# Small attention with scores from two 64-row tiles, its key matrix masked out of PSUM, and an earlier fill of the sorted rows

**Profiler page.** How to read it: one execution, slowest core, us unless ns; L and a number is a source line. 1 busy time by engine, 2 the same in 40 slices (tenths; PEclk the granted TensorE clock), 3 DMA queues, 4 the chain that set the end, 5 groups by cost and what they waited for, 6 DMA issues and landing times.

```text
span 1936.1 us, 43280 instructions
## 1 busy us (share of the span) xinstructions
PE 1672.3 (86%) x10551; PEld 1403.8 (73%) x10552; DVE 1337.1 (69%) x3793; ACT 1188.3 (61%) x3430; POOL 1022.8 (53%) x1789
## 2 busy tenths in 40 slices
PE   4999999999999579999999957899999994208887
PEld 2999999999999457766777754677787773208776
DVE  6888888888888757777777755788778875204443
ACT  1666666666666347777777731688888882105554
POOL 2455555555554314444444420677777771575555
PEclk8999999999999769999999978799999996559999
DMA  6000000000000550000000000000000003113330
GB/s 200 2 0 0 0 0 0 0 0 0 0 0 1 105 61 1 1 0 0 0 0 0 1 6 0 1 12 11 11 11 11 11 11 98 39 30 48 49 45 17
DMA packets 53836, 37.85 MB, mean 20 GB/s; under 512 B 10496, under 2 KB 49564, under 8 KB 53556
## 3 DMA queue, kind: packets, MB, share of 16 engines
q1 hardware_dynamic: 41508, 30.99, 6.7%
q0 software_dynamic: 12272, 6.22, 2.3%
HBM read 22.00 MB, written 17.86 MB: 21 GB/s over the span
## 4 chain that ended last, share of the span: by engine, by line
PE 49%; issue 11%; DVE 11%; POOLq 10%; DVEq 6%; POOL 6%; ACT 4%; ACTq 1%; DMA 1%; SPq 1%
PE bank L288 19%; PE bank L1525 6%; PE bank L1549 6%; PE bank L1517 6%; PE bank L1557 3%; DVE parts L1120 3%; ACT bank L1360 3%; POOL sorted_x L677 2%; POOLq L537 2%; POOLq L646 2%; DVEq L1283 2%; POOLq L667 1%; POOLq L644 1%; DVEq L1288 1%; DVE arena L1104 1%
## 5 line engine op out<-in xcount | busy, mean ns | idle before, releaser
L288 PE MATMUL bank<-parts 128*128 128x512 f32 x2304 | 596.2, 404 | 15.9 <-DVE parts L1120 4.0
L288 PEld LDWEIGHTS bank<-parts 128*128 128x128 f32 x2304 | 415.9, 189 | 141.4 <-DVE parts L1120 61.4
L612 POOL TENSOR_TENSOR parts<-arena,parts 128x512 fp32r<-128x512 f32 x128 | 164.8, 1287 | 223.6 <-ACT parts L1353 223.6
L1360 ACT ACTIVATE bank<-bank,vecT 128x512 f32<-128x512 f32 x256 | 169.5, 662 | 108.7 <-PE bank L288 106.4
L1321 ACT ACTIVATE arena<-bank,small 128x128 f32<-128x128 f32 x512 | 180.3, 378 | 81.2 <-DVE small L1039 81.2
L1418 ACT ACTIVATE arena<-bank,small 128x128 f32<-128x128 f32 x512 | 146.4, 369 | 26.6 <-issue 18.0
L689 POOL DMA_INDIRECT out<-arena x71 | 110.1, 1551 | 82.1 <-DVE arena L1299 78.7
L1131 DVE TENSOR_TENSOR bank<-bank,arena 128x512 f32<-128x512 f32 x128 | 89.3, 698 | 83.5 <-ACT bank L1360 83.5
L1328 ACT ACTIVATE arena<-bank 128x512 f32<-128x512 f32 x128 | 76.5, 598 | 111.2 <-PE bank L288 106.3
L1484 ACT ACTIVATE arena<-bank,arena 128x128 f32<-128x128 f32 x284 | 81.2, 369 | 83.8 <-PE bank L1769 83.8
L1703 PE MATMUL bank<-arena 128*128 128x512 f32 x256 | 125.8, 614 | 3.1 <-DVE arena L1242 2.3
(11 more groups left out here) (339 smaller groups left out, 3837.0 us busy)
## 6 DMA issues: line engine op xcount, KB each, us to landing
sorted_x<-empty SPq DMA_DIRECT2D x1, 4579.5 KB, 35.8
arena<-sorted_x SPq DMA_DIRECT2D x71, 64.5 KB, 1.8
out<-big SPq DMA_DIRECT2D x16, 256.0 KB, 2.3
wide<-ids_rows SPq DMA_DIRECT2D x3, 896.0 KB, 10.6
big<-in_L_ffn_w SPq DMA_DIRECT2D x1, 2048.0 KB, 9.6
con<-in_constants SPq DMA_DIRECT2D x1, 1683.5 KB, 7.1
out<-arena POOLq DMA_INDIRECT x71
sorted_x<-wide,arena POOLq DMA_INDIRECT x64, 2.3
```

The source lines that it names most:

```text
L288: last = eng.matmul(dst, lhs[a], rhs[b], start=start and k == 0, stop=stop and k == 2)
L612: pool.tensor_tensor(hid_lo[:, c % 4], hid[:, (c // 2) % 2], hid_hi[:, c % 4].bitcast(F32), ALU.subtract).then_inc(lo_even, 1)
L1360: act.activation(ring[c % 4][:], ring[c % 4][:], ACT.Gelu, bias=fb1[:, c:c + 1]).then_inc(gelu_done, 1)
```

**Timings so far.**

| what | before |
|---|---|
| time, median of 2 runs (lowest to highest) | 1935.39 us (1934.99 to 1935.79) |
| the profiled execution's own time | 1937.91 us |
| its span | 1936.1 us |
| mean granted TensorE clock | 0.927 |
| busy: PE, PEld, DVE | 1672.3 us (86%), 1403.8 us (73%), 1337.1 us (69%) |
| busy: ACT, POOL | 1188.3 us (61%), 1022.8 us (53%) |

**Computes.**

```python
n = layernorm(h)                     # 128 x 128
q, k, v = n @ wq, n @ wk, n @ wv     # biases added
s = q_head @ k_head.T * 16 ** -0.5   # 8 heads, 128 x 128 each
ctx = softmax(s) @ v_head
x2 = h + ctx @ wo
n3 = layernorm(x2)                   # to the router, and as a row to the routed experts
```

**Change tried.** The key matrix holds four heads side by side, 512 columns. Its rows 0 to 63 belong to heads 0 to 3 and its rows 64 to 127 to heads 4 to 7. VectorE makes it from PSUM in one instruction that adds the bias and applies the mask, into one of two buffers; `kT` is gone. The scores are two matmuls over 64 rows each, one on the lower and one on the upper half of the rows. GpSimd makes no key matrix; it copies `n3` to `named` instead of ScalarE. The fill of `sorted_x` is issued ahead of the feed-forward weights.

```diff
-        "head_of_row": (i[:, None] // DK == np.arange(HEADS)[None, :]) * 1.0,
+        "head_in_half": (i[:, None] // DK % 4 == np.arange(4)[None, :]) * 1.0,
...
-        km, pts2 = room(HEADS, P), room(HEADS, P)
+        km, pts2 = room(2, 4, P), room(HEADS, P)
...
 sync
+            sp.wait_ge(empty_ready, 1)
+            sp.dma_start(sorted_x.rearrange("(p c) d -> p c d", p=P),
+                         empty.unsqueeze(1).broadcast_to([P, tiles, P + 1])).then_inc(emptied, 16)
             sp.wait_ge(f_zeroed, 1)
...
-            sp.wait_ge(empty_ready, 1)
-            sp.dma_start(sorted_x.rearrange("(p c) d -> p c d", p=P),
-                         empty.unsqueeze(1).broadcast_to([P, tiles, P + 1])).then_inc(emptied, 16)
...
 gpsimd
-                if on(j + 1):
-                    wait(pool, d_s, 2 * j + 2)
-                    wait(pool, d_qv, j + 2)
-                    pool.tensor_tensor(km[:, 4:8, :], kT.unsqueeze(1).broadcast_to([P, 4, P]),
-                                       const("head_of_row")[:, 4:8].unsqueeze(2).broadcast_to([P, 4, P]),
-                                       ALU.mult).then_inc(d_km1, 1)
+                if on(j - 6):
+                    wait(pool, d_n3, j - 5)
+                    pool.tensor_copy(named[:, at(j - 6), 0:P], n3[:, par % 2].unsqueeze(1)).then_inc(d_named, 1)
...
 vector
+                if on(j + 1):
+                    wait(dve, d_qkv, j + 2)
+                    dve.scalar_tensor_tensor(km[:, (par + 1) % 2], A[1][:, P:2 * P].unsqueeze(1).broadcast_to([P, 4, P]), bk_col,
+                                             const("head_in_half").unsqueeze(2).broadcast_to([P, 4, P]),
+                                             ALU.add, ALU.mult).then_inc(d_km, 1)
                 if on(j):
                     largest(0)
-                if on(j + 1):
-                    wait(dve, d_s, 2 * j + 1)
-                    wait(dve, d_qv, j + 2)
-
-                    dve.tensor_tensor(km[:, 0:4, :], kT.unsqueeze(1).broadcast_to([P, 4, P]),
-                                      const("head_of_row")[:, 0:4].unsqueeze(2).broadcast_to([P, 4, P]),
-                                      ALU.mult).then_inc(d_km0, 1)
-                if on(j):
                     largest(1)
...
 scalar
                     wait(act, d_s, 2 * j)
-                    wait(act, d_km0, j + 1)
-                    wait(act, d_km1, j + 1)
                     wait(act, d_pv, j - 2)
-                    wait(act, d_qkv, j + 2)
-                    act.activation(kT, A[1][:, P:2 * P], ACT.Identity, bias=bk_col)
+                    wait(act, d_km, j + 2)
...
                     wait(act, d_t3, upto(j + 2, nb + 8), own=True)
+                    wait(act, d_named, j - 6, own=True)
                     wait(act, d_rs3, j - 4, own=True)
-                    act.activation(n3[:, (par + 1) % 2], x2[:, (par - 1) % 2], ACT.Identity, bias=mrc, scale=rsc)
-                    act.activation(named[:, at(j - 5), 0:P], x2[:, (par - 1) % 2].unsqueeze(1), ACT.Identity, bias=mrc, scale=rsc)
-                    act.drain().then_inc(d_n3, 1)
+                    act.activation(n3[:, (par + 1) % 2], x2[:, (par - 1) % 2], ACT.Identity, bias=mrc, scale=rsc).then_inc(d_n3, 1)
...
 tensor
-                    for h, ready in enumerate((d_km0, d_km1)):
-                        wait(pe, ready, j + 1)
+                    for h in range(2):
+                        m = slice(64 * h, 64 * h + 64)
                         wait(pe, d_exp, 2 * j + h - 1)
-                        pe.matmul(C[h][:], qT[:, par % 2], half(km, h), start=True, stop=True).then_inc(d_s, 1)
+                        pe.matmul(C[h][:], qT[m, par % 2], km[m, par % 2].rearrange("p h k -> p (h k)"), start=True,
+                                  stop=True).then_inc(d_s, 1)
```

More of the change, by code:

```diff
@@ L266, in build @@
         c_pe, c_dve, c_act, c_factors = sem("c_pe"), sem("c_dve"), sem("c_act"), sem("c_factors")
-        (d_mv1, d_rs1, d_n2, d_qkv, d_qv, d_km0, d_km1, d_pv, d_ctx, d_x2, d_lg, d_mv3, d_rs3, d_hadd, d_n3) = (
-            sem(f"d_{n}") for n in ("mv1", "rs1", "n2", "qkv", "qv", "km0", "km1", "pv", "ctx", "x2", "lg", "mv3",
+        (d_mv1, d_rs1, d_n2, d_qkv, d_qv, d_km, d_named, d_pv, d_ctx, d_x2, d_lg, d_mv3, d_rs3, d_hadd, d_n3) = (
+            sem(f"d_{n}") for n in ("mv1", "rs1", "n2", "qkv", "qv", "km", "named", "pv", "ctx", "x2", "lg", "mv3",
                                     "rs3", "hadd", "n3"))
@@ L371, in build @@
         qT, n2, x2, n3 = room(2, P), room(2, P), room(2, P), room(2, P)
-        kT, ctxs, bv_all, be2_all = (room(P) for _ in range(4))
+        ctxs, bv_all, be2_all = (room(P) for _ in range(3))
         assert used[0] <= raw_end
```

**Predicted.** The prediction took TensorE to bound the small attention after GpSimd's relief: 6.06 us less 0.2 and 0.48 gives 5.4 us; at 5.45 us, 64 steps save 39 us, giving 1897 us, range 1874 to 1925 us.

**Effect.** Faster: a run takes 1.1% less time than it did.

| what | after |
|---|---|
| time, median of 2 runs (lowest to highest) | 1913.28 us (1913.23 to 1913.34) |
| ratio to before | 0.9886, 95% interval 0.9843 to 0.9928 |
| the profiled execution's own time, its span | 1913.23 us, 1911.4 us |
| mean granted TensorE clock | 0.931 |
| from VectorE's first instruction of phase 3 to its first of phase 4 | 393.9 us (1199.81 to 1593.71); before 415.9 us (1202.55 to 1618.44) |

The kernel is 22.1 us, or 1.1%, faster. Phase 3, the small attention, is 22.0 us shorter, which is the whole of it. The profiled execution before was also 2.5 us slower than the median before.

A forecast was written before the change was run, and what follows sets the result against it.

The forecast's parts named there:

- The prediction's sum for TensorE: TensorE's step in the small attention: 6.06 us less 0.2 us of waiting and 0.48 us of overlap gives 5.4 us.
- a wait of TensorE: In the small attention, the scores' weight load waits for GpSimd's half of the key matrix, 0.2 us a step.
- GpSimd sets the step before, and is relieved: Small attention: GpSimd's 6.06 us a step loses 1.38 us, gains 0.5 us for the copy, and becomes 5.2 us.
- TensorE then sets the step, at 5.4 us: Small attention after the change: TensorE bounds the step at 5.4 us, as GpSimd needs only 5.2 us.
- The overlap is worth 0.48 us a step: Score matmuls: two 64-row tiles partly overlap, taken as 0.48 us a step between bounds of nothing and 0.97 us.
- TensorE without the overlap: TensorE's step in the small attention with only the 0.2 us wait taken off 6.06 us, no overlap counted.
- 64 steps of 0.6 us, 39 us: Small attention: at 5.45 us a step, 64 steps save 0.6 us each, 39 us in all.
- The fill is worth nothing: The fill is waited for only in phase 4, so issuing it earlier gains nothing.
- The slower side: Small attention: no overlap, two mode changes at 0.2 us each, TensorE 6.26 us a step, 1948 us; slower's chance 0.05.

**Why the prediction was right about the direction and the range, and where it was wrong.**

The prediction was 1897 us with a range of 1874 to 1925 us; measured were 1913.3 us against 1935.4 us. The main cause of the gain is that the key matrix is no longer masked in SBUF on GpSimd and VectorE side by side, where the two engines stopped each other. With the score matmuls put back to all 128 rows, so that no row tiles were left, the kernel still took 1917.6 us; with a multiply of 512 columns put back on GpSimd alone, whose result nothing reads, it took 1930.3 us, so that some 16 of the 22 us were given back. ScalarE's relief and VectorE's masking out of PSUM were not tried each by itself.

That the time fell in the range was in part luck. The prediction's sum for TensorE took two terms off the step, 0.48 us for the overlap of the two row tiles and 0.2 us for a wait of TensorE. In the kernel the overlap bought 1.4 us in all; the gain came with the relief, which was to bring only the 0.2 us.

- **GpSimd sets the step before, and is relieved.** The prediction read the chain of waits through GpSimd and took 6.06 us down to 5.2 us for it. The direction was right, and the copy estimated at 0.3 us took 291 ns. But the chain hid a part: GpSimd and VectorE stopped each other, and VectorE, too, waited for no other engine from 1300 to 1400 us of the kernel before, so its own instructions had to get shorter as well. A GpSimd instruction of 217 ns took 650 ns beside VectorE's half of the masking, and VectorE's two normalisations of 340 and 341 ns took 562 and 469 ns beside GpSimd's half. With GpSimd's multiply put back, steps in which it held up no VectorE instruction stayed at 5.78 us, and in a stretch in which a small VectorE instruction took 0.87 to 0.99 us beside it, instead of 0.17 us, four steps took 6.17 us each. The Trainium skill, "SBUF — State Buffer", Who interferes with whom, says that a VectorE instruction with two SBUF inputs contends with GpSimd's reads, and that whichever of VectorE and GpSimd has the shared ports makes the other wait for the whole instruction. The traces agree on the masking: the old one had two SBUF inputs, the new one reads its large input from PSUM, and the GpSimd instruction inside it keeps 0.22 us. They agree on the waiting too: the held-up instructions end within 0.1 us of the end of the large one. The VectorE instructions that GpSimd's multiply held up have one SBUF tile as input, though, not two.
- **TensorE then sets the step, at 5.4 us.** This is the step that failed. VectorE sets it, at 5.76 us. The prediction said that VectorE still writes 512 elements a row and gave it no price, though VectorE had little room: its chain in the changed kernel is nearly all its own instructions, its sequencer and issue time. With the mask cut from 512 to 128 columns the kernel took 1900.0 us, close to the predicted time, and four steps took 5.47 us each, close to the 5.4 us forecast for TensorE; what was missing was that VectorE had to give 0.4 us a step too.
- **The overlap is worth 0.48 us a step.** The size was about right. The scores went from 1.72 us to 1.32 or 1.41 us in two steps of the changed kernel, so 0.3 to 0.4 us, and to 1.06 to 1.41 us, 0.55 us less on average, in four steps with VectorE's mask cut to 128 columns. With both score matmuls on rows 0 to 63, one row tile, they took 1.91 us, and over all 128 rows 1.72 us: in the changed kernel the tiles save some 0.5 to 0.6 us by their overlap and seem to lose 0.2 us to going in and out. The Trainium skill, "TensorEngine Tiling (Array Packing)", Key Properties, says that tiles can load and multiply in parallel and that a change of mode drains the engine; the overlap is measured, and the 0.2 us fits a drain. In the kernel this saving bought only 1.4 us of phase 3, since VectorE held the step. With VectorE's mask cut the tiles were worth 16 us (ratio 0.9805 with them, 0.9888 with all 128 rows).
- **TensorE without the overlap.** The prediction's 6.06 us less 0.2 us of waits gave 5.86 us. With the score matmuls over all 128 rows and the mask cut to 128 columns four steps took 5.73 us each, with TensorE busy 70.00 of 70 us. With the matmuls over all 128 rows alone and the full mask, phase 3 was 1.4 us longer than in the changed kernel. So the relief alone could take the step there, and the tiles were not needed for it.
- **64 steps of 0.6 us, 39 us.** The prediction took 5.45 us a step, slightly above its own sum of 5.4 us. It was 0.33 us a step and 22 us, because VectorE held the step at 5.76 us.
- **The fill is worth nothing.** This held. With the fill put back behind the weights the ratio was 0.9906 (0.9878 to 0.9934), against 0.9886, and its two lowest times, 1913.2 and 1913.6 us, were those of the changed kernel.
- **The slower side.** As its way to a slower time the prediction named tiles that do not overlap and two mode changes of TensorE at 0.2 us each. The tiles do overlap, and the 0.2 us that may be the price of both changes is more than covered by that.

One thing stays open. With both matmuls on one tile the kernel took 1989.5 us, and the longer step explains only 23 us of the 76 us over the changed kernel; the granted clock was 0.87 to 0.96 in that phase. Why it fell there, and not with the matmuls over all 128 rows, where TensorE was also busy 70.00 of 70 us, was not tried.

**What to carry to other kernels.**

When a step is bound on one engine and others have no more idle time than issue gaps, price the step of every engine after the change, also of the one whose work stays the same; here two limits, TensorE at 5.73 us without tiles and VectorE at 5.76 us, lay side by side. From all 128 rows and the full mask, the tiles alone shortened phase 3 by 1.4 us and the narrower mask alone by 1.1 us, but both together by 16.7 us. Compare the mean duration of unchanged instructions where VectorE and GpSimd run together: a small instruction that takes three times its usual time ends with the large one of the other engine, and where the step hangs on one of the two engines, that is time to be had, here by reading the large one's input from PSUM. Here it mattered which of the two started first: 0.05 us ahead of the multiply the scaling took 0.17 us, and 0.07 us behind it 0.99 us. Two 64-row tiles in fp32 saved 0.3 to 0.4 us of the 1.72 us of two matmuls of 512 columns in the changed kernel and 0.55 us where VectorE was relieved, less than half in both.

**What the runs showed that was not expected.**

- Two 64-row matmuls of 512 columns on one row tile took 1.91 us, more than the 1.72 us of two matmuls over all 128 rows.
- With both on one row tile the granted clock from 1260 to 1620 us was 0.87 to 0.96 while TensorE was busy 40.00 of 40 us in each stretch of 40 us; with the matmuls over all 128 rows it stayed at 1.00 from 1230 to 1560 us under an equally full TensorE.
- The same GpSimd multiply cost next to nothing in one part of the phase (5.78 us a step) and 0.4 us a step in another (6.17 us), within one execution: 236 ns was the mean of VectorE's small scaling from 1300 to 1400 us and 544 ns from 1400 to 1500 us.
